# A rounded attention stage: VectorE's order of peaks, rounding and norm statistics

**Profile.** The page is one execution under the profiler, slowest core; times in us unless marked ns, Lnnn a source line. Parts: engine busy times, 40 slices in busy tenths (PEclk is TensorE's granted clock), DMA queues, the critical chain, the costliest instruction groups (busy, mean ns, idle before and its releaser), DMA issues. The chain is left out here.

```text
span 1042.0 us, 15458 instructions
## 1 busy us (share of the span) xinstructions
PE 889.3 (85%) x4720; PEld 669.7 (64%) x4720; DVE 607.2 (58%) x1474; ACT 404.2 (39%) x1116; POOL 345.4 (33%) x416
## 2 busy tenths in 40 slices
PE   7748899978997989999999899578887699999930
PEld 6524556646775878888888588435545387777720
DVE  4746799962443775566772267558876492332335
ACT  3324566652332422333331022167766133333322
POOL 7501122231111222222220011434442157777734
PEclk9977999998998999999999899789999699999975
DMA  7753333007000000000000500000101221333334
GB/s 262 223 145 104 100 91 93 12 2 308 1 1 1 1 1 1 1 1 1 0 0 1 221 33 1 1 0 21 41 21 41 88 115 31 102 103 102 103 119 161
DMA packets 35352, 69.10 MB, mean 66 GB/s; under 512 B 4369, under 2 KB 27281, under 8 KB 34385
## 3 DMA queue, kind: packets, MB, share of 16 engines
q1 hardware_dynamic: 29744, 55.76, 15.6%
q0 software_dynamic: 5536, 12.46, 3.8%
HBM read 49.33 MB, written 18.74 MB: 65 GB/s over the span
## 5 line engine op out<-in xcount | busy, mean ns | idle before, releaser
L1129 PE MATMUL ff_u<-XT,pack 128*128 128x256 f32 (+1 forms) x640 | 141.0, 379 | 0.8 <-PEq L1005 0.8
L1129 PEld LDWEIGHTS ff_u<-XT,pack 128*128 128x128 f32 x640 | 120.8, 190 | 17.3 <-issue 0.9
L680 DVE TENSOR_REDUCE at_neg_max<-at_row 128x2 f32<-128x512 f32 x128 | 84.7, 677 | 33.4 <-PE at_row L508 33.0
L238 POOL TENSOR_SCALAR n_spread<-n_moments 128x2 f32<-128x2 f32 x40 | 8.9, 224 | 256.2 <-DVE n_moments L212 255.5
L1184 ACT ACTIVATE ff_act<-ff_u 128x256 f32<-128x256 f32 (+1 forms) x80 | 33.2, 426 | 149.1 <-PE ff_u L1129 149.0
L626 ACT ACTIVATE at_probs<-at_col 128x512 f32<-128x512 f32 x128 | 69.5, 595 | 50.9 <-PE at_col L523 50.8
L1152 PE MATMUL ff_y<-pack,ff_hidden 128*128 128x256 f32 x368 | 82.8, 385 | 2.9 <-DVE ff_hidden L1318 2.9
L1152 PEld LDWEIGHTS ff_y<-pack,ff_hidden 128*128 128x128 f32 x368 | 70.4, 193 | 13.2 <-DVE ff_hidden L1318 3.7
L2362 PE MATMUL mx<-pack,ex_x_t 128*128 x188 | 63.7, 461 | 0.6 <-ACT ex_x_t L2422 0.6
L1311 DVE TENSOR_TENSOR ff_hidden<-ff_act,ff_u 128x256 f32<-128x256 f32 x64 | 26.5, 417 | 57.0 <-ACT ff_act L1184 57.0
L777 POOL DMA_DIRECT2D qs<-at_turned_max x32 | 17.3, 545 | 125.3 <-ACT at_turned_max L649 125.3
(11 more groups left out here) (312 smaller groups left out, 2004.3 us busy)
## 6 DMA issues: line engine op xcount, KB each, us to landing
pack<-in_pack SPq DMA_DIRECT2D x1, 6424.0 KB, 18.0
pack<-in_pack SPq DMA_DIRECT2D x1, 4352.0 KB, 14.2
rows<-X SPq DMA_DIRECT2D x16, 256.0 KB, 2.3
m_down<-in_pack SPq DMA_DIRECT2D x1, 4096.0 KB, 12.4
pack<-expert_out SPq DMA_DIRECT2D x8, 512.0 KB, 3.9
parts_q<-ph_parts_q SPq DMA_DIRECT2D x8, 384.0 KB, 2.8
parts_k<-ph_parts_k SPq DMA_DIRECT2D x8, 384.0 KB, 3.6
qs<-parts_q SPq DMA_DIRECT2D x16, 192.0 KB
```

Of the source, the lines that this page charges most:

```text
L680: eng.tensor_reduce(neg_max[:, t, G * g + 2 * pair:G * g + 2 * pair + 2], bank_row[:, 2 * pair:2 * pair + 2, :], AX.X, ALU.max, negate=Tru ...
L1129: last = eng.matmul(bank_u[slot(b, u)][:, w, :], weights[:, i, col:col + P], c.XT[:, bass.ds(i * B * S + S * b.n, S)], start=i == 0, stop= ...
```

**Old kernel.**

| | before |
|---|---|
| time, median of 3 runs | 1040.06 us (1039.03 to 1043.6) |
| the profiled execution's own time | 1043.78 us |
| its span | 1042.0 us |
| PE busy | 889.3 us (85%) |
| DVE (VectorE) busy | 607.2 us (58%) |
| ACT (ScalarE) busy | 404.2 us (39%) |
| POOL (GpSimd) busy | 345.4 us (33%) |
| score matmuls (L1677) of this stage start | from 678.5 to 794.2 us |

**Reference program.**

```python
def _qdq(x):
    s = jnp.maximum(jnp.max(jnp.abs(x), axis=-1, keepdims=True) / 127.0, 1e-08)
    return jnp.clip(jnp.round(x / s), -127.0, 127.0) * s
B, N, C = x.shape            # 8, 256, 256
M = cond.shape[1]            # 64
H = NUM_HEADS                # 16, so Dh = 16
q = _qdq(x) @ _qdq(wq).T + bq
kv = cond @ wkv.T + bkv
k, v = jnp.split(kv, 2, axis=-1)
...
attn = jax.nn.softmax(jnp.einsum('bnhd,bmhd->bhnm', q, k) * scale, axis=-1)
o = jnp.einsum('bhnm,bmhd->bnhd', attn, v).reshape(B, N, C)
out = _qdq(o) @ _qdq(wp).T + bp
...
x = _layernorm(x + _L1_xattn_ref(...), axis=-1)
```

**Change tried.** In VectorE's round the first quarter's peak and subtraction come ahead of the rounding of the next rows, and the norm's statistics and their aggregation come ahead of the fourth quarter's peak. No instruction is added or taken out.

```diff
 def main(n, a, b, z):
     if z:
         round_o(z)
+    if a:
+        less_peak(a, 0)
     if n:
         round_x(n)
     if a:
-        less_peak(a, 0)
         less_peak(a, 1)
         less_peak(a, 2)
     if z:
         add(z)
-    if a:
-        less_peak(a, 3)
-    if z:
         stats(z)
         aggregate(z)
     if a:
+        less_peak(a, 3)
         add_up(a, 0)
     if z:
         normalise(z)
```

**Forecast.** It took the attention stage's chain through all engines, with VectorE's order deciding waits, as the bound: 1040.1 + 3.85 - 2.0 = 1041.9, taken as 1041.8 us. Range 1038.0 to 1045.0; within 0.5% 0.83.

**Outcome.** The edit hardly moved the run time (+0.36%).

The changed kernel took 1044.53 us (median of 20 executions, 1039.96 to 1047.73) against 1040.68 us before (20 executions, 1038.56 to 1043.60). The ratio is 1.0036 with a 95% interval of 1.0025 to 1.0047: slower by about 3.8 us.

What follows compares the result with a forecast made beforehand.

Steps and rivals of the forecast that it cites:

- a loss of 3.85 us in the first two scored rounds: Attention stage, first two scored rounds: rounding, done in idle time before, now follows the first peak and delays the other quarters.
- a gain of about 2.0 us in the settled ones: Settled attention rounds: first peak starts about 1.0 us earlier, shortening three to four periods, about 2.0 us in all.
- the way to a bad end: First rounds: longer gaps keep TensorE at its lower clock two more rounds, about 2 us each, giving 1046; slower 0.10.
- 1.75 us on the first scored round: First scored round: rounding after the first peak delays the other quarters about 1.75 us on the chain; 0.29 was idle anyway.
- 2.1 on the second: Second scored round: rounding after the first peak delays the other quarters by 2.1 us, on the chain.
- the settled period go from 16.19 to about 15.6 us: Settled rounds: copy at about 764.1 instead of 764.49, about 0.2 more from statistics and transposes; period 16.19 to about 15.6.
- count the round before these as neutral: Attention stage: three to four gaining periods counted; loss charged only to the first two scored rounds, 1.75 and 2.1 us.

**Why the prediction was right as a whole and wrong in its parts.**

The forecast was no change beyond half a per cent, 1041.8 us, from two terms: a loss of 3.85 us in the first two scored rounds and a gain of about 2.0 us in the settled ones. The measured time is 1044.53 us, inside the range of 1038.0 to 1045.0, near its upper end, and 0.36% above before. So the bound held, but the change is not neutral: it is slower by 3.85 us, clear of noise, where the forecast stood 1.7 us above before.

**The main cause of the loss.** In the second scored round VectorE had rounded the next rows while it waited for scores. Behind the first quarter's peak, where the change put it, the same 2.11 us of rounding holds up the second, third and fourth quarter of the scores. With this one swap alone, in this one round, the kernel took 1045.44 us against 1040.57, a ratio of 1.0046 (1.0029 to 1.0064), and the distance from the second scores to the third grew from 13.40 to 16.57 us. In the changed kernel, where that distance is the same 16.57 us, 2.1 of the 3.17 us are the later start of the third quarter's exponentials on ScalarE. Most of the rest is TensorE, which after a pause of 2.30 us ran its last scores and the product with the values at half speed, at a granted clock of 0.53 where it had been 1.00; ScalarE waited 0.96 us for that product, and had not waited before. In a second trace of the changed kernel the clock rose sooner, that wait was 0.53 us and the distance 16.15. The prediction had named a lower clock in the early rounds only as the way to a bad end, two rounds of 2 us each; it came as 0.5 to 1 us in one round.

**The split of the early loss was wrong; that its sum came near is luck.** The prediction put 1.75 us on the first scored round and 2.1 on the second, 3.85 in all; with both swapped and the rest as before, the kernel took 1045.42 us against 1040.91 (4.5 us by the medians) and its scores spread over 3.0 to 3.4 us more than in the two traces of before. But the first scored round lost nothing: 15.9 us from the first scores to the second, against 15.7 and 16.0. Counted from the scores, ScalarE turned to the next rows 1.5 us later there (12.23 us behind them in place of 10.70), near the 1.75 foreseen, yet TensorE's projection of those rows ran at the full clock and took 1.99 us in place of 3.64, which gave 1.65 back. The sum stayed near because three errors nearly cancel: 1.75 us that did not come stand against about 1.1 more in the second scored round and 1.1 in the round after it, which the next paragraph tells of. The prediction's terms give 1.85 us in all, the measured distances 2.1.

**The gain was counted on one side only.** The prediction had the settled period go from 16.19 to about 15.6 us, because ScalarE's output copy no longer waits for TensorE, three to four times. It went to 15.68 in both traces of the changed kernel, four times: 2.0 us, by the mechanism foreseen. (The working has a slip: the third quarter's exponentials at 761.5 and 2.69 us of ScalarE's work give 764.2 for the start of the copy, not 764.1. That is 9.3 us behind the scores, and 9.30 was measured.) The step that failed was to count the round before these as neutral: in the first round that has old rows to norm, ScalarE had only 0.48 us of waiting to save, while rounding made the third quarter's exponentials 1.7 us later, and the round went from 14.59 to 15.69 us. So the later rounds net about 0.9 us, not 2.0. With the new order in all rounds but the first two scored ones the kernel took 1041.63 us against 1040.91, a ratio of 1.0007 (0.9992 to 1.0022): a gain that small cannot be told from none. With the statistics' new place alone the ratio was 0.9999 (0.9983 to 1.0015).

**What stays open.** Over the eight scores the changed kernel is 2.1 us longer than before (110.90 and 110.51 us against 108.76 and 108.41), and the medians differ by 3.85 us. The traces don't settle the remaining 1.7 us. A gap of this size comes back in each kernel that moves a first peak: its median against before stands higher than its scores' spread by about 1.3 us with the new order in the first two scored rounds, 1.7 in the second alone, and 1.6 in the later rounds alone, where the scores are shorter and the median is not; with the statistics alone the gap is nil. Each of these gaps is about as large as its interval, but they all point one way, so moving a first peak probably costs some 1.5 us more than the scores show, whichever the rounds; why and where, no run here shows. Two traced executions of the very same kernel differ by 1.6 to 2.1 us between the last scores and the next stage alone, and the one swap's own trace, from an execution at its kernel's median, is 1.4 us longer there than the second trace of before and 1.1 us longer behind it. That the new order more often leaves TensorE at the lower clock in these stretches is possible; one or two traces of each kernel cannot show it.

**What to carry to other kernels.**

Moving a piece of work behind a wait is worth its time only in the rounds in which it was in the way; where it had filled a wait for nothing, as in the rounds that fill a pipeline, the move can put its whole time on the chain, as the 2.1 us of rounding in the second scored round. With eight sequences three of the seven distances between scores belong to the filling and only four gain, so read each of the first rounds by itself before multiplying a settled round's gain.

**What the runs showed of the hardware.**

TensorE's clock made about 1 us of the loss and gave 1.65 us back in two neighbouring rounds of the same kernel. It gave it back in the first scored round. Timeline of the second sequence's projection and of ScalarE's copy that releases it, first the kernel before, then after:

```profile
689.20 0.69 ACT L1781 ACTIVATE ra_x_t<-ra_q 128x512 f32<-128x512 f32 x1
689.94 3.64 PE L1664 MATMUL ra_q<-ra_x_t,cross_weight_q 128*128 128x256 f32 x8 [3.72 <-ACT ra_x_t L1781]
```

```profile
690.91 0.68 ACT L1781 ACTIVATE ra_x_t<-ra_q 128x512 f32<-128x512 f32 x1
691.64 1.99 PE L1664 MATMUL ra_q<-ra_x_t,cross_weight_q 128*128 128x256 f32 x8 [2.00 <-ACT ra_x_t L1781]
```

This went with the order in every trace: 3.48 to 3.65 us in the five with the old order in that round, 1.99 in the three with the new one. The windows view shows when the clock was low. Columns: stretch, its length, busy time (and instructions) of PE, PEld (TensorE's weight loads), DVE, ACT and POOL, granted clock, DMA share, GB/s; first before, then after.

```profile
686.00:690.00 4.00, 0.28 (x4) 0.06 (x1) 1.33 (x3) 4.00 (x26) 0.00 (x0) 1.00 0.00 0
690.00:694.00 4.00, 4.00 (x13) 3.15 (x14) 1.71 (x6) 1.24 (x4) 1.95 (x2) 0.57 0.00 0
```

```profile
686.00:690.00 4.00, 3.65 (x14) 2.42 (x12) 2.05 (x3) 4.00 (x27) 3.46 (x4) 0.57 0.02 4
690.00:694.00 4.00, 2.35 (x13) 2.10 (x14) 0.35 (x1) 2.89 (x12) 0.00 (x0) 1.00 0.00 0
```

Both orders have a stretch at the lower level (1.2 GHz); it lies in another place. In the old order TensorE had worked for 0.28 us of the four when the clock fell, and the projection ran low. In the new order the fourth scores came later, the low stretch lay over their end and the transposes behind them, while ScalarE had work of its own until 690.91 and waited for none of it; TensorE had then worked for 3.65 us of the four and ran the projection at 2.4 GHz. So the first delay moved the low stretch onto work off the chain, and the next, 2.1 us long, put one on the chain behind a pause of 2.30 us and cost up to 1 us more. The Trainium skill (TensorE: Matmul & The Clock Gate, in Part 1, What's actually happening) says that "the default state is throttled, and activity releases the throttle"; the trace agrees, with the clock at 1.00 behind 3.65 us of work in four and at 0.57 behind 0.28.

Further on, in the emptying rounds, the same output product took 1.99 us in one execution and 3.47 or 3.78 in others of the same kernel. A trace of one execution is therefore good for distances that repeat, here the scores to a few hundredths of a microsecond in settled rounds, and not for a difference of 2 us in the whole span.
